# Four score banks instead of two in some key tiles of a masked attention

### Which function is being tuned?

```python
x = x + _L0_xattn_ref(_layernorm(x), ctx, ...)
x = x + _L0_ffn_ref(_layernorm(x), ...)
x = x + _L1_xattn_ref(_layernorm(x), ctx, ctx, mask, ...)
x = x + _L1_ffn_ref(_layernorm(x), ...)

def _L1_xattn_ref(q, k, v, mask, ...):        # EMBED 256, 16 heads of 16
    ...
    energy = jnp.einsum('nqhd,nkhd->nhqk', qp, kp)
    energy = jnp.where(mask == 0, jnp.float32(-1e+20), energy)
    attention = jax.nn.softmax(energy / np.float32(np.sqrt(EMBED)), axis=3)
    out = jnp.einsum('nhql,nlhd->nqhd', attention, vp).reshape(N, -1, EMBED)
    return out @ fo_w.T + fo_b
```

### Which lines change?

The bank of each head's scores comes from a list. In the last two tiles of each group (11 and 12) and in all tiles of the last group the four heads use banks 0, 1, 6 and 7, elsewhere 0 and 1 in turn as before. A head's scores wait for the exponential that last read the same bank. The first scores into bank 6 in tile 11 wait for all maxima of the next group, and the second half of the maxima of a group waits for the exponentials two groups before. The last output projection, which had a bank for each of its four row tiles (4 to 7), packs two row tiles to a bank (4 and 5), and signals once for two.

```diff
--- before.py
+++ after.py
@@ -1304,12 +1304,28 @@
     return jobs
 
 
+def score_banks():
+
+
+
+    banks, free, last = [], [], {}
+    for G in range(NGB):
+        for i in range(NKT):
+            for h in range(GH):
+                bank = (0, 1, 6, 7)[h] if i >= NKT - 2 or G == NGB - 1 else h % 2
+                free.append(last.get(bank, 0))
+                banks.append(bank)
+                last[bank] = len(banks)
+    return banks, free
+
+
 def attention_c(k, A):
 
 
     nc, ps = k.nc, k.ps
     n = NormSems(k, "nc", "nc")
     JOBS = misc_jobs()
+    BANKS, FREE = score_banks()
 
     ld_k = [k.sem(f"d_ld_k{i}") for i in range(NS)]
     ld_q = [k.sem(f"d_ld_q{i}") for i in range(NS)]
@@ -1572,6 +1588,8 @@
                 m = NM * G + u
                 if u == 0 and G >= 1:
                     pe.wait_ge(m_row, 2 * G)
+                if u == 1 and G >= 2:
+                    pe.wait_ge(exped, GH * NKT * (G - 1))
                 if u == 0:
                     pe.wait_ge(ld_q[G % NS], 16 * 3 * (G // NS + 1))
                     pe.wait_ge(ld_k[G % NS], 16 * len(TERMS) * (G // NS + 1))
@@ -1600,10 +1618,12 @@
                 if h == 0 and i == 0:
                     pe.wait_ge(m_row, 2 * (G + 1))
                     pe.wait_ge(ones, NS)
-                if u >= 2:
-                    pe.wait_ge(exped, u - 1)
-                pe.matmul(ps[0:w, h % 2, :], k.identb[0:w, 0:w], maskT[0:w, i, :], start=True, stop=False)
-                pe.matmul(ps[0:w, h % 2, :], kS[0:KROWS + 3, G % NS, h, i * P:i * P + w],
+                if FREE[u]:
+                    pe.wait_ge(exped, FREE[u])
+                if i == NKT - 2 and h == 2 and G + 1 < NGB:
+                    pe.wait_ge(mx_v, NM * (G + 2))
+                pe.matmul(ps[0:w, BANKS[u], :], k.identb[0:w, 0:w], maskT[0:w, i, :], start=True, stop=False)
+                pe.matmul(ps[0:w, BANKS[u], :], kS[0:KROWS + 3, G % NS, h, i * P:i * P + w],
                           qS[0:KROWS + 3, G % NS, h, :], start=False, stop=True).then_inc(s_mm, 1)
 
             def values(T):
@@ -1663,9 +1683,9 @@
                 pe.wait_ge(k.loaded_late, 16 * 3)
                 read_of(pe, ("ot", NB - 1, c))
                 for t in range(NT):
-                    mm = pe.matmul(ps[:, LAST + t, 0:D], oT[:, c, t * P:(t + 1) * P], k.woC[:, c, :],
-                                   start=c == 0, stop=c == NC - 1)
-                    if c == NC - 1:
+                    mm = pe.matmul(ps[:, LAST + t // 2, t % 2 * D:(t % 2 + 1) * D], oT[:, c, t * P:(t + 1) * P], k.woC[:, c, :],
+                                   start=c == 0 and t % 2 == 0, stop=c == NC - 1 and t % 2 == 1, skip_group_check=True)
+                    if c == NC - 1 and t % 2 == 1:
                         mm.then_inc(f_last, 1)
 
             for u in range(NM):
@@ -1755,7 +1775,7 @@
                         act.wait_ge(s_mm, GH * T + h + 1)
                         if h == 0 and T >= 2:
                             act.wait_ge(pv_mm, T - 1)
-                        nc.scalar.activation(prob[0:w, T % 2, h, :], ps[0:w, h % 2, :], ACT.Exp, scale=SCALE_C).then_inc(exped, 1)
+                        nc.scalar.activation(prob[0:w, T % 2, h, :], ps[0:w, BANKS[GH * T + h], :], ACT.Exp, scale=SCALE_C).then_inc(exped, 1)
                     if g == 0 and b >= 1 and i in (4, 5):
                         turned(("ot", b - 1, i - 4), oT, i - 4)
                     if g == 1 and b >= 1 and i in (3, 4):
@@ -1873,8 +1893,8 @@
             v.wait_ge(r.n.normed, NT * (NB - 1))
             for t in range(NT + 1):
                 if t < NT:
-                    v.wait_ge(f_last, t + 1)
-                    v.tensor_tensor(k.xl[:, t, :], ps[:, LAST + t, 0:D], xb[:, (NB - 1) % 2, t, :], ALU.add).then_inc(x_last, 1)
+                    v.wait_ge(f_last, t // 2 + 1)
+                    v.tensor_tensor(k.xl[:, t, :], ps[:, LAST + t // 2, t % 2 * D:(t % 2 + 1) * D], xb[:, (NB - 1) % 2, t, :], ALU.add).then_inc(x_last, 1)
                 if t >= 1:
                     v.wait_ge(x_last, t)
                     v.bn_stats(r.n.memory.stats[:, t - 1, :], k.xl[:, t - 1, :]).then_inc(r.n.stats, 1)
```

### Where does the old version spend its time?

How to read it: one execution, slowest core, us unless ns; L and a number is a source line. 1 busy time by engine, 2 the same in 40 slices (tenths; PEclk the granted TensorE clock), 3 DMA queues, 4 the chain that set the end, 5 groups by cost and what they waited for, 6 DMA issues and landing times. The chain is left out here.

```text
span 2302.3 us, 27809 instructions
## 1 busy us (share of the span) xinstructions
PE 2134.2 (93%) x10471; PEld 1169.5 (51%) x10584; DVE 1276.6 (55%) x2640; ACT 783.7 (34%) x1534; POOL 621.6 (27%) x572
## 2 busy tenths in 40 slices
PE   6999999999999999999859989999999999995994
PEld 4666666756675666656613333333333333324673
DVE  4424664266535663466477677667766676712332
ACT  2412211221112111221105545555555555561221
POOL 4320001200010000000060444127622841414674
PEclk9999999999999999999959989999999999997997
DMA  8861000200010000000083464336433532103996
GB/s 292 222 186 48 1 0 13 68 10 1 1 47 29 1 1 10 1 1 1 19 194 55 120 204 88 56 71 155 104 74 68 129 77 45 47 24 125 272 202 153
DMA packets 105116, 185.01 MB, mean 80 GB/s; under 512 B 38151, under 2 KB 66645, under 8 KB 104216
## 3 DMA queue, kind: packets, MB, share of 16 engines
q1 hardware_dynamic: 86584, 153.24, 25.9%
q0 software_dynamic: 18400, 30.00, 5.4%
HBM read 127.38 MB, written 65.25 MB: 84 GB/s over the span
## 5 line engine op out<-in xcount | busy, mean ns | idle before, releaser
L1785 DVE CUSTOM_DVE_ANT_0 ps<-ps,maskN 128x801 f32<-128x801 f32 (+1 forms) x512 | 501.9, 1011 | 187.9 <-PE ps L1582 179.5
L1758 ACT ACTIVATE d_prob<-ps 128x512 f32<-128x512 f32 (+1 forms) x832 | 471.6, 596 | 381.9 <-PE ps L1606 379.4
L1606 PE MATMUL ps<-qS,kS 99*128 99x512 bf16 (+1 forms) x832 | 318.7, 383 | 7.9 <-issue 4.4
L1582 PE MATMUL ps<-kS,qS 96*128 96x512 bf16 (+2 forms) x1024 | 271.3, 347 | 37.5 <-DMA qS<-q_parts 21.8
L1605 PE MATMUL ps<-maskT,identb 128*128 128x512 bf16 (+1 forms) x751 | 291.4, 388 | 10.9 <-ACT d_prob L1758 10.9
L780 PE MATMUL ps<-oxB,og_or_pT 128*128 128x256 f32 x1024 | 244.9, 383 | 0.0
L797 PE MATMUL ps<-vxB,b_xT 128*128 128x512 f32 x512 | 241.1, 594 | 0.0
L1618 PE MATMUL ps<-d_prob,vaug 128*32 128x512 f32 (+1 forms) x1664 | 225.8, 609 | 0.0
L1605 PEld LDWEIGHTS ps<-maskT,identb 128*128 128x128 bf16 (+1 forms) x832 | 81.9, 98 | 283.1 <-ACT d_prob L1758 197.0
L567 POOL COPY val_or_prob<-val_or_prob 128x64 f32<-128x64 f32 x128 | 30.3, 236 | 658.8 <-DVE val_or_prob L1024 658.8
L780 PEld LDWEIGHTS ps<-oxB,og_or_pT 128*128 128x128 f32 x1024 | 186.1, 190 | 32.1 <-issue 8.3
(11 more groups left out here) (281 smaller groups left out, 2663.6 us busy)
## 6 DMA issues: line engine op xcount, KB each, us to landing
kS<-k_parts SPq DMA_DIRECT2D x96, 200.1 KB, 7.1
c_rawN<-in_mask SPq DMA_DIRECT2D x16, 800.5 KB, 6.7
e_w<-in_D_w SPq DMA_DIRECT2D x20, 640.0 KB, 6.6
c_rawT<-in_maskT SPq DMA_DIRECT2D x24, 512.0 KB
k_parts<-x_k SPq DMA_DIRECT2D x16, 600.4 KB
table<-xr POOLq DMA_DIRECT2D x16, 578.0 KB
e_buf<-table SPq DMA_DIRECT2D x32, 289.0 KB, 3.9
kS<-in_D_w SPq DMA_DIRECT2D x12, 640.0 KB, 6.0
```

Source lines behind the costliest of these rows:

```text
L1582: mm = pe.matmul(ps[:, 4 + 2 * (m % 2) + a, 0:w], qS[0:KROWS, G % NS, h, t * P:(t + 1) * P], kS[0:KROWS, G % NS, h, at:at + w], start=True ...
L1606: pe.matmul(ps[0:w, h % 2, :], kS[0:KROWS + 3, G % NS, h, i * P:i * P + w], qS[0:KROWS + 3, G % NS, h, :], start=False, stop=True).then_in ...
L1758: nc.scalar.activation(prob[0:w, T % 2, h, :], ps[0:w, h % 2, :], ACT.Exp, scale=SCALE_C).then_inc(exped, 1)
L1785: v.tensor_tensor_reduce(banks, banks, maskN[:, t, MO[half]:MO[half] + w], 1.0, -3.0e38, ALU.add, ALU.max, mp[:, t, h, half:half + 1]).the ...
```

### How fast was the old version?

| what | value |
|---|---|
| median time | 2303.23 us (runs 2301.85, 2303.23, 2776.39) |
| the profiled execution | 2304.46 us, its span 2302.3 us |
| busy TensorE / VectorE / ScalarE / GpSimd | 93% / 55% / 34% / 27% |
| the masked attention in the span | about 1206 to 2086 us |
| its last group, without maxima | about 2031 to 2077 us |
| matmuls of the scores (L1606), count, mean | 832, 383 ns |
| exponentials (L1758), count, mean | 832, 596 ns |
| halves of maxima on VectorE (L1785), count, mean | 512, 1011 ns |
| granted TensorE clock, 1206 to 1300 / 1300 to 1400 us | 0.97 / 0.93 |
| granted TensorE clock, 1400 to 2077 us | 1.00 |

### What was expected?

The prediction took TensorE to bound the masked attention. It summed 21.5 us for 43 tiles, less 1.5 us and 0.7 us, to 19 us, all on the path, and forecast 2284 us, range 2278 to 2292 us.

### What happened to the run time?

New time over old: 0.9901, so faster.

| | before | changed |
|---|---|---|
| median | 2304.74 us (10 runs, 2298.95 to 2776.39) | 2280.44 us (9 runs, 2276.36 to 2287.58) |
| span of the profiled execution | 2302.3 us | 2278.4 us |
| last copy of the sums, from which the end is computed | 2077.64 us | 2055.84 us |

The ratio is 0.9901 (95% interval 0.9888 to 0.9915), so about 23 us less: 0.0099 x 2304.7. The run of 2776.39 us is left out of the ratio. The 2280.44 us of the changed kernel lie inside the range of 2278 to 2292 us, and within 2% of the kernel before.

What follows compares the result with a forecast made beforehand.

Steps and rivals of the forecast that it cites:

- TensorE is the bound, and the third head's wait is what two banks cost: Masked attention: TensorE over 96% busy; third head waits for bank 0, about 0.5 us a tile, 21.5 us in all.
- ScalarE does not become the bound: Tile without maxima: four exponentials take 2.2 us on ScalarE, against about 2.8 us of TensorE work, values included.
- The maxima have slack in tile 11: Tile 11: VectorE's slack before copying the rows is 1.8 us, more than the 0.5 us by which TensorE comes earlier.
- Three groups lose the gain of tile 11, 1.5 us: Transposes waited for VectorE in four cases: one the prologue, in the other three tile 11's saving is lost, 1.5 us.
- The coarser signal of the last projection costs 0.7 us: End of the masked attention: the last projection's coarser signal puts about 0.7 us on the path, an estimate.
- The clock could take the gain back: Masked attention: granted 0.93 of 1300 to 1400 us reaches four more stretches, about 7 us each; time about 2312 us.

### Why was the prediction right?

The main cause is that TensorE no longer waits for the exponential of the head two before. The scores of four heads took 1.85 us instead of 2.32 us in a tile without maxima, and that came straight off the end: groups 3 to 14 took 0.98 us less each on average (654.94 to 643.23 us in all, two tiles with four banks a group), and the last group, of 13 such tiles, took 6.55 us less (46.14 to 39.59 us). A kernel with the same four banks but the old waits had groups of 51.25 us and a last group of 46.15 us again, and took 2300.97 us against 2280.44 us for the whole change. Of the 23.9 us between the two profiled executions, 18.4 us come from what the prediction counted, against its 19 us; the other 5.5 us were in no term of it. Without them the time would have been about 2286 us (2304.7 - 18.4), inside the range too, so the hit on the range isn't owed to them.

- **TensorE is the bound, and the third head's wait is what two banks cost.** Right. The estimate was 0.5 us a tile; measured were 6.55 / 13 = 0.50 us in the last group and 0.98 / 2 = 0.49 us elsewhere. The Trainium skill, "Perfetto Trace Analysis", section Matmuls, says that independent groups of matmuls should rotate through different banks, so that the reading of one overlaps the next ones' matmuls. By that rule, the trace agrees, with a limit that the runs add: four banks with the old waits did nothing for the last group (46.15 us), and with three banks instead of four a head waited for its bank only once in it (40.65 us against 39.59 us).
- **ScalarE does not become the bound.** Right: four exponentials take 2.06 us in a tile of 2.85 us.
- **The maxima have slack in tile 11.** Right for a usual group: VectorE's idle time before it copies the turned rows fell from 2.91 to 2.47 us. All maxima were in before the third head's scores of that tile wanted bank 6, so this new wait cost nothing there: the third head starts 0.44 us after the second.
- **Three groups lose the gain of tile 11, 1.5 us.** The reading was wrong, and the size came near by luck. The profile lists 17.3 us in 4 times in which the transposes of the maxima waited for VectorE, and the prediction took these for the prologue and three groups, at 0.5 us each. The list counts the weight loads' queue and the matmuls' queue each for themselves; on the matmuls there were two waits, one ahead of the first group and one in group 2. Group 2 loses more than one tile's gain: the wait of its transposes grew from 5.83 to 7.31 us. Against the kernel with four banks and the old waits, groups 0 to 2 together took 0.9 us less (169.70 to 168.80 us), where three times 0.98 us would be 2.9 us. So 2.0 us are missing, not 1.5 us, and only group 2's part is the waiting. Group 2 took 0.2 us more instead of 0.98 us less (59.06 to 59.30 us, at a granted clock of 0.94 both times), which loses 1.2 us; group 1 kept its gain (55.97 to 54.87 us). Group 0 shows hardly any gain (54.67 to 54.63 us), but its granted clock was 0.93 in the changed kernel, against 0.95; against the kernel before, which also had 0.93 there, it gained (55.80 to 54.63 us).
- **The coarser signal of the last projection costs 0.7 us.** The traces bear the size out where the clock is alike: the stretch from the last copy of the sums to the aggregation took 7.99 us before, at a granted clock of 0.79, and 8.78 us with the packing alone, at 0.81. Of these 0.79 us, 0.67 lie behind the last of its matmuls (1.03 against 1.70 us to the aggregation), where VectorE now has two row tiles left to add instead of one. In the times it is too small to see: with the packing alone the kernel took 2303.11 us, ratio 1.0003 (0.9991 to 1.0014). The clock moves this stretch more: with the same packed projection it took 7.53 us at a granted clock of 1.00 (2.4 GHz throughout), its 8 matmuls 1.97 us, and 9.56 us in the changed kernel at 0.61 (a mix of 1.2 and 2.4 GHz), its 8 matmuls 3.75 us.
- **The clock could take the gain back.** It did not: the granted clock stayed 1.00 in the last group, where TensorE was busy for 39.15 of 39.59 us. In group 2 it did move, the other way. It fell while TensorE was idle ahead of the transposes: before, it was 1.00 in the first 1.55 us of the idle time and 0.50 (1.2 GHz) in the other 4.28 us; after, 1.00 in 3.84 us and 0.50 in 3.47 us. In the kernel before, the matmuls of the scores of tile 12 still took 0.63 us each, while after the change they took 0.38 us again, though the idle time was the longer one. The two timelines, before and after:

```profile
1365.84 1.55 PE L1590 MATMUL ps<-identb,d_m 128*3 128x128 bf16 x13 [5.83 <-DVE d_m L1137]
...
1372.38 0.63 PE L1606 MATMUL ps<-qS,kS 99*65 99x512 bf16 x1
```

```profile
1365.12 1.55 PE L1608 MATMUL ps<-identb,d_m 128*3 128x128 bf16 x13 [7.31 <-DVE d_m L1137]
...
1368.82 0.38 PE L1626 MATMUL ps<-qS,kS 99*65 99x512 bf16 x1
```

From the transposes to the end of the group, the granted clock was 0.56 before and 0.79 after. The view of stretches shows it in its third column from the right, behind the length and the busy times and counts of TensorE, its weight loads, VectorE, ScalarE and GpSimd:

```profile
1365.84:1376.56 10.72, 10.65 (x50) 3.36 (x52) 2.22 (x3) 2.37 (x4) 5.41 (x1) 0.56 0.21 38
```

```profile
1365.12:1373.02 7.90, 7.83 (x50) 3.19 (x52) 2.23 (x3) 2.05 (x5) 5.41 (x1) 0.79 0.15 32
```

The sum was 19 us: 21.5 us for 43 tiles, less 1.5 us for three groups and 0.7 us for the coarser signal. The ratio gives 23 us. The first two terms make 20 us for the masked attention, and what the waits are worth there is the time with four banks and old waits (870.75 us) less that of the changed kernel (851.62 us): 19.1 us. It is 11.67 us of groups 3 to 14, 6.56 us of the last group and 0.90 us of groups 0 to 2.

The profiled executions differ by 23.9 us (2302.3 to 2278.4 us). Beside the 19.1 us these are 3.2 us of groups 0 and 2 and 3.7 us of the experts' stage, less 1.6 us behind the last copy of the sums and 0.5 us ahead of the first group. Of the 1.6 us, about 0.7 are the coarser signal, which leaves 18.4 us for what the prediction counted; the other 0.9 us go with the lower clock there. The 3.2, 3.7 and 0.5 us belong to no term of the prediction. The attention of the kernel before took 873.96 us, 3.2 us more than with four banks and the old waits; of these 2.05 us lie in group 2 (61.11 against 59.06 us, at a granted clock of 0.89 against 0.94) and 1.13 us in group 0 (55.80 against 54.67 us, at 0.93 against 0.95). With only the projection packed they took 61.06 and 55.61 us again (at 0.89 and 0.93), and the median was that of the kernel before; but a kernel with four banks in the last group alone, whose groups 0 and 2 have the banks and waits of before, took 59.45 and 55.25 us (at 0.94 and 0.94). So the four banks in these groups are not needed for it, and what makes the lower clock end sooner stays open.

The 0.15% by which the kernel with the old waits was faster than the kernel before goes for the greater part with the clock too. Its ten runs had a mean granted clock of 0.9673, the 19 runs of the kernel before beside them 0.9665. Among runs of one kernel 0.001 of it goes with 2 to 3 us (with the packing alone from 2308.04 us at 0.965 to 2296.29 us at 0.969), which makes about 2 of the 2.9 us, an estimate. The experts' stage, whose code is the same, took between 213.00 and 216.95 us in the seven traces, so the 3.7 us there are within what unchanged code shows.

### What carries over to other kernels?

When a matmul pipeline waits for the reader of its banks, read the starts of the matmuls, not the waits' totals: 0.40 us lost between the second and third head, with 0.12 us more behind it, told the gain of 0.5 us a tile, while the waits listed for the matmuls came to only 3.7 of the 6.55 us of the last group. Ask how many banks in flight the reader's delay needs: here the exponential frees the first bank 1.30 us after its scores start, and the fourth head's scores are due at 1.32 us, so the third bank brings nearly all: with three banks the last group took 40.65 us, with four 39.59 us and with two 46.14 us. A count of waits may hold the same wait for the weight load and for the matmul, so it must be split before it is multiplied.

### What did the runs show of the hardware that was not expected?

Two small casts of the maxima on VectorE (16 values in each partition) lasted in group 2 until GpSimd's large operation beside them ended. The timelines of both engines in the changed kernel, and the same two casts in the group before the last, where GpSimd has no such operation:

```profile
1355.53 3.59 DVE L1131 CAST d_m<-d_m 128x16 bf16<-128x16 f32 x1
1359.15 0.18 DVE L1133 TENSOR_TENSOR d_m<-d_m 128x16 f32<-128x16 f32 x1
1359.36 5.48 DVE L1135 CAST d_m<-d_m 128x16 bf16<-128x16 f32 x1
```

```profile
1353.46 5.62 POOL L1531 TENSOR_SCALAR maskN<-c_rawN 128x1601 bf16<-128x1601 int32 x1
...
1359.16 5.65 POOL L1531 TENSOR_SCALAR maskN<-c_rawN 128x1601 bf16<-128x1601 int32 x1
```

```profile
2008.31 0.18 DVE L1131 CAST d_m<-d_m 128x16 bf16<-128x16 f32 x1
2008.53 0.17 DVE L1133 TENSOR_TENSOR d_m<-d_m 128x16 f32<-128x16 f32 x1
2008.74 0.18 DVE L1135 CAST d_m<-d_m 128x16 bf16<-128x16 f32 x1
```

GpSimd runs four such operations in 22.80 us, with less than 0.1 us between them. The second ends at 1359.08 us and the third at 1364.81 us; VectorE's casts end at 1359.12 and 1364.84 us. All seven traces have it: the first cast took between 2.15 and 3.59 us, by when it began, the second 5.48 or 5.49 us, and each ended 0.03 to 0.04 us after an operation of GpSimd. So each cast seems to wait for the operation that GpSimd has begun, and between the two casts GpSimd begins its next. The transposes' start is then set by GpSimd and not by when TensorE arrives: they started 0.72 us earlier after the change (1365.84 to 1365.12 us), and GpSimd's four operations too (1348.45 to 1347.73 us), while TensorE was there 2.2 us earlier (1365.84 - 5.83 against 1365.12 - 7.31). The Trainium skill, "SBUF — State Buffer", section Who interferes with whom, says that the port pair which VectorE and GpSimd share is an exclusive lock for the whole instruction, and that casts can take it. By that rule, the trace agrees; no run here took the GpSimd operations away.
